# A graph attention kernel: the inverse root between the layers on GpSimd, and the head blocks in a closer order

### Which function is being tuned?

```python
def _gat_layer(x, src, dst, W, b, a, g, beta, N, concat):
    h = x @ W.T + b
    d = W.shape[0]
    s_src = h @ a[:d]
    s_dst = h @ a[d:]
    score = s_src[src] + s_dst[dst]
    e = jnp.exp(-jax.nn.leaky_relu(score, ALPHA))
    h_prime = jax.ops.segment_sum(e[:, None] * h[dst], src, num_segments=N)
    mu = jnp.mean(h_prime, axis=-1, keepdims=True)
    var = jnp.var(h_prime, axis=-1, keepdims=True)
    h_prime = (h_prime - mu) * jax.lax.rsqrt(var + LN_EPS) * g + beta
    return jax.nn.elu(h_prime) if concat else h_prime
...
heads = [_gat_layer(embeds, src, dst, W_heads[i], ..., concat=True) for i in range(H)]
x = jnp.concatenate(heads, axis=1)
out = _gat_layer(x, src, dst, W_out, b_out, a_out, g_out, beta_out, N, concat=False)
```

### Which lines change?

The square root with its epsilon on ScalarE and the reciprocal on VectorE are replaced: VectorE adds 64 times epsilon to the sum of squares, and GpSimd raises the result to the power of minus one half. The missing factor, the root of 64, is multiplied into the gains once. GpSimd scales the two early blocks before the loop. In that loop it scales block n-1 after it has centred block n. ScalarE makes the features of block n-2 ahead of the squares of block n. TensorE's product follows its block's transposes by one block where it was two. VectorE's steps are closer by one block as well.

```diff
@@ gpsimd
+            nc.gpsimd.memset(minus_half[:, :, :], -0.5)
@@
+            def head_scaled(n):
+
+                a, b = HEAD_BLOCKS[n].start, HEAD_BLOCKS[n].stop
+                pool.wait_ge(head_scales, n + 1)
+                link(nc.gpsimd.tensor_tensor(head_var[:, a:b, :], head_var[:, a:b, :], minus_half[:, 0:b - a, :], ALU.pow))
+                for t in HEAD_BLOCKS[n]:
+                    y = work[:, t, :].rearrange("p (h d) -> p h d", h=HEADS)
+                    nc.gpsimd.tensor_tensor(y, y, head_var[:, t, :].unsqueeze(2).to_broadcast([P, HEADS, D]), ALU.mult).then_inc(head_normed, 1)
+
+            for n in range(HEAD_EARLY):
+                head_scaled(n)
             for n in range(HEAD_EARLY, len(HEAD_BLOCKS) + 3):
-                if 2 <= n < len(HEAD_BLOCKS) + 2:
-                    pool.wait_ge(head_scales, n - 1)
-                    for t in HEAD_BLOCKS[n - 2]:
-                        ...
                 if n < len(HEAD_BLOCKS):
                     pool.wait_ge(head_sum, n + 1)
...
+                if HEAD_EARLY < n <= len(HEAD_BLOCKS):
+                    head_scaled(n - 1)
@@ scalar
-            for n in range(HEAD_EARLY):
-                head_deviations(n)
-            for n in range(HEAD_EARLY, len(HEAD_BLOCKS) + 2):
+            for n in range(HEAD_EARLY, len(HEAD_BLOCKS) + HEAD_EARLY):
+                head_features(n - HEAD_EARLY)
                 if n < len(HEAD_BLOCKS):
                     for t in HEAD_BLOCKS[n]:
                         head_square(t)
-                if HEAD_EARLY < n <= len(HEAD_BLOCKS):
-                    head_deviations(n - 1)
-                if n >= 2:
-                    head_features(n - 2)
@@ tensor
-                for n in range(len(HEAD_BLOCKS) + 2):
+                for n in range(len(HEAD_BLOCKS) + 1):
                     if n < len(HEAD_BLOCKS):
                         head_transposes(n)
-                    if n >= 2:
-                        head_dense(n - 2)
+                    if n >= 1:
+                        head_dense(n - 1)
@@ vector
+            def head_scale(n):
+
+                a, b = HEAD_BLOCKS[n].start, HEAD_BLOCKS[n].stop
+                dve.wait_ge(square_used, b)
+                v.tensor_scalar(head_var[:, a:b, :], head_var[:, a:b, :], EPS * D, None, ALU.add).then_inc(head_scales, 1)
@@ in beside_heads
+                    if step == 6:
+                        head_scale(n)
@@
+            link(v.tensor_scalar(cols[:, 0:4], cols[:, 0:4], float(D) ** 0.5, None, ALU.mult))
@@
-            for n in range(HEAD_EARLY, len(HEAD_BLOCKS) + 5):
-                if 2 <= n < len(HEAD_BLOCKS) + 2:
-                    head_scale(n - 2)
+            for n in range(HEAD_EARLY, len(HEAD_BLOCKS) + HEAD_EARLY + 2):
                 if n < len(HEAD_BLOCKS):
                     head_sums(HEAD_BLOCKS[n])
                     head_means(n)
                 if HEAD_EARLY < n <= len(HEAD_BLOCKS):
-                    head_variances(n - 1)
-                if 3 <= n < len(HEAD_BLOCKS) + 3:
-                    head_elu(n - 3)
-                if n >= 5:
-                    for t in HEAD_BLOCKS[n - 5]:
+                    head_squares(HEAD_BLOCKS[n - 1])
+                    head_scale(n - 1)
+                if n < len(HEAD_BLOCKS) + HEAD_EARLY:
+                    head_elu(n - HEAD_EARLY)
+                if n >= HEAD_EARLY + 2:
+                    for t in HEAD_BLOCKS[n - HEAD_EARLY - 2]:
                         dense("2", C, 1, s_src2, tab_2, t)
```

More of the change, by code:

```diff
@@ L103, in build @@
         eps = sb("eps", [P, 1])
+        minus_half = sb("minus_half", [P, 4, HEADS])
         scratch = sb("scratch", [P, 12 * HD])
@@ L329, in build @@
         head_sum = sem("head_sum")
-        head_vars = sem("head_vars")
-        head_std = sem("head_std")
         head_scales = sem("head_scales")
@@ L494, in _ @@
             gather_layer1("1", table_1, W1)
-            for n in range(HEAD_EARLY, len(HEAD_BLOCKS) + 3):
-                if 2 <= n < len(HEAD_BLOCKS) + 2:
-                    pool.wait_ge(head_scales, n - 1)
-                    for t in HEAD_BLOCKS[n - 2]:
-                        y = work[:, t, :].rearrange("p (h d) -> p h d", h=HEADS)
-                        nc.gpsimd.tensor_tensor(y, y, head_var[:, t, :].unsqueeze(2).to_broadcast([P, HEADS, D]), ALU.mult).then_inc(head_normed, 1)
+            def head_scaled(n):
[7 more added lines that the diff above has]
+                head_scaled(n)
+            for n in range(HEAD_EARLY, len(HEAD_BLOCKS) + 3):
                 if n < len(HEAD_BLOCKS):
@@ L1424, in _ @@
             dve.wait_ge(sum_free["1"], GROUPS + 4)
[L1427 to L1431, removed]
             def head_elu(n):
@@ L1439, in head_elu @@
                     v.scalar_tensor_tensor(out=z, in0=exp_block(n, k)[:, 0:w], scalar=-1.0, in1=z, op0=ALU.add, op1=ALU.max).then_inc(z_made, 1)
-            dve.wait_ge(square_used, HEAD_BLOCKS[HEAD_EARLY].start)
-            dve.sem_inc(head_vars, HEAD_EARLY)
-            for n in range(HEAD_EARLY, len(HEAD_BLOCKS) + 5):
-                if 2 <= n < len(HEAD_BLOCKS) + 2:
-                    head_scale(n - 2)
+            for n in range(HEAD_EARLY, len(HEAD_BLOCKS) + HEAD_EARLY + 2):
                 if n < len(HEAD_BLOCKS):
```

### What did one profiled run look like?

One profiled execution on the slowest core, in us unless ns is written; L12 is line 12 of the kernel. 1 busy time (PEld: TensorE's weight loads), 2 busy tenths in 40 slices (PEclk: granted clock), 3 DMA queues, 4 the chain that ended last, 5 costly groups with the idle time before them and its releaser, 6 DMA issues. The chain is left out here.

```text
span 2887.2 us, 46356 instructions
## 1 busy us (share of the span) xinstructions
PE 2251.1 (78%) x14916; PEld 1666.6 (58%) x14916; DVE 1919.1 (66%) x4212; ACT 1735.0 (60%) x5133; POOL 1915.1 (66%) x1999
## 2 busy tenths in 40 slices
PE   7888889888887898666687889888867677777773
PEld 3777778778876888433453444444436555555552
DVE  8998788778775888432265888888886344344346
ACT  2787888788876889333344555555548455555544
POOL 2001777777777777777746777777755677777774
PEclk7999899989986999655598999999988877788776
DMA  2001222222235222222266777777751344443445
GB/s 69 1 14 37 52 52 52 52 52 51 51 50 54 52 51 52 62 52 53 52 95 181 212 208 209 207 207 210 210 99 35 98 107 105 106 106 105 107 100 77
DMA packets 114882, 270.48 MB, mean 94 GB/s; under 512 B 34543, under 2 KB 51670, under 8 KB 114646
## 3 DMA queue, kind: packets, MB, share of 16 engines
q0 software_dynamic: 89088, 245.53, 35.2%
q1 hardware_dynamic: 25558, 21.98, 2.4%
HBM read 250.96 MB, written 16.42 MB: 93 GB/s over the span
## 5 line engine op out<-in xcount | busy, mean ns | idle before, releaser
L425 POOL DMA_INDIRECT rows_near<-table_a,s_idx_S x464 | 459.7, 991 | 194.5 <-issue 110.0
L1148 DVE TENSOR_TENSOR work<-work,bank 128x129 f32 (+2 forms) x928 | 390.3, 421 | 288.2 <-PE bank L807 199.4
L425 POOL DMA_INDIRECT rows_near<-table,s_idx_S x464 | 447.4, 964 | 170.6 <-issue 126.2
L425 POOL DMA_INDIRECT rows_near<-table_b,s_idx_D x464 | 452.5, 975 | 141.4 <-issue 108.2
L425 POOL DMA_INDIRECT given<-table,s_idx_S x464 | 447.6, 965 | 141.7 <-issue 124.4
L807 PE MATMUL bank<-rows_near,oh 128*128 128x129 f32 x1856 | 379.1, 340 | 160.8 <-ACT rows_near L540 129.0
L933 PE MATMUL bank<-scratch,oh 128*128 128x512 f32 x928 | 437.7, 616 | 28.0 <-DVE scratch L1388 28.0
L807 PEld LDWEIGHTS bank<-rows_near,oh 128*128 128x128 f32 x1856 | 293.6, 227 | 233.8 <-ACT rows_near L540 165.8
L637 ACT ACTIVATE e_att<-lrelu 128x32 f32<-128x32 f32 (+1 forms) x232 | 50.4, 217 | 599.6 <-DVE lrelu L1377 599.6
L793 PE MATMUL bank<-rows_near,sort_ring 128*128 128x240 bf16 (+1 forms) x1680 | 321.3, 275 | 66.1 <-ACT sort_ring L528 64.6
L793 PE MATMUL bank<-scratch 128*128 128x240 bf16 (+1 forms) x1680 | 320.3, 274 | 62.4 <-ACT scratch L528 61.3
(11 more groups left out here) (217 smaller groups left out, 4354.9 us busy)
## 6 DMA issues: line engine op xcount, KB each, us to landing
rows_near<-table_a,s_idx_S POOLq DMA_INDIRECT x464, 2.5
rows_near<-table_b,s_idx_D POOLq DMA_INDIRECT x464, 2.5
rows_near<-table,s_idx_S POOLq DMA_INDIRECT x464, 3.6
given<-table,s_idx_S POOLq DMA_INDIRECT x464, 3.7
table<-scratch SPq DMA_DIRECT2D x25, 260.0 KB, 3.0
table<-scratch SPq DMA_DIRECT2D x25, 128.5 KB, 2.9
xs<-in_x SPq DMA_DIRECT2D x1, 3072.0 KB
out_x<-scratch SPq DMA_DIRECT2D x24, 128.0 KB, 1.7
```

The source lines that it names most:

```text
L425: nc.gpsimd.indirect_dma_start(out=to, out_offset=None, in_=table[:, :], in_offset=bass.IndirectOffsetOnAxis(ap=s_idx[order][:, c:c + 1], ...
L1148: v.tensor_add(a, a, psum).then_inc(sum_free[o], 1)
```

### What were the times without the change?

| what | us |
|---|---|
| time of the kernel, median of three runs (3303.80 to 3311.72) | 3304.42 |
| span of the profiled execution | 2887.2 |
| TensorE / VectorE / ScalarE / GpSimd busy in it | 2251.1 / 1919.1 / 1735.0 / 1915.1 |
| last sum of the first attention layer done on VectorE | 2147.3 |
| last exponential of the stage between the layers done on ScalarE | 2229.9 |
| first one-hot of the second attention layer on ScalarE | 2245.25 |
| first gather of the second attention layer on GpSimd | 2248.91 |

### What was expected?

It took a serial ring through TensorE, ScalarE and VectorE as the new bound: first evacuation near 2178, three 19 us turns to 2235, then 9, 5, 8 and 2 us to about 2259, 13 us later: 3317 us, range 3300 to 3338.

### Faster or slower?

Change in run time: +0.78%.

The changed kernel takes 3330.77 us (median of four runs, 3329.64 to 3332.00), the kernel before 3307.47 us beside it (3303.80 to 3311.72): a ratio of 1.0078, 95% interval 1.0063 to 1.0093. It is slower by about 23 us.

The account below looks back on a forecast made before the run.

Parts of the forecast that it names:

- ScalarE sets the pace, and the change takes about 17 us from it: Between the attention layers: ScalarE busy without a gap until 2229.9 us; removing table loads and roots saves about 17 us.
- One serial ring of 16.4 to 19.5 us a block, 19 us taken: Between the attention layers: product, transposes, features, elu, evacuation run serially, 16.4 to 19.5 us, against about 11 to 12.5 before.
- The power costs 2 us and is mostly hidden: On GpSimd between the attention layers: no profile row shows the power; taken as 2 us an operation, mostly hidden in gaps.
- The first evacuation 16 us sooner: After the first attention layer: first evacuation of a product, at 2193.9 us before, was put near 2178.
- The attention layer ends as before: End of the first attention layer: the prediction named no change in its length and gave it no term.
- The sum: Stage between the attention layers: first evacuation, three turns and the remaining work added to about 2259 us, against 2245.25 before.
- 13 us in all, 3317 us: Stage between the attention layers ends about 13 us later, only 3 us at full clock; kernel 3317 us.
- 24 were taken: Behind the fourth block's evacuation: 9 us of product, 5 us for the short last block, 8 and 2 us of products.
- 57 us taken: First to fourth block's evacuation: three turns of 19 us, from near 2178 to 2235 us.
- The strongest way to the other side, a looser ring for about 3282 us: Whole stage: ring looser than read, ScalarE stays the bound, loads come off whole, about 3282 us; chance of faster 0.13.

### Why was the prediction right in its direction and short in size?

In this part the stage is what lies between the last gather of the first attention layer and ScalarE's first one-hot of the second: 119.9 us before and 142.1 us after. A turn is the time from the first evacuation of one block's product banks on VectorE to that of the next block's.

The main cause of the slower kernel is the order of TensorE's product, which now follows its block's transposes by one block where it was two. With the product of block m ahead of the transposes of block m+2, while VectorE still evacuates block m-1 only after the elu of block m+1, each block's product, transposes, features, elu and evacuation run one after another, as a ring: 19.0, 18.9 and 18.0 us a block where it had been 10.5 to 11.6. With the product alone put back two blocks behind, the changed kernel fell from 3330.8 to 3305.9 us; with only that order brought into the kernel before, it rose from about 3303 to 3342.4 us. All the rest of the change together, which is the changed kernel with the product put back, is worth 0.7 us of the stage (119.2 for 119.9) and no time clear of noise (3305.9 beside 3303.2 us).

- **ScalarE sets the pace, and the change takes about 17 us from it.** The loads went as forecast: between the layers ScalarE lost twelve table loads (2 x 7.7 us) and seven roots. That it had been busy without a gap is true from 2158.2 us on; ahead of that it had waited 6.4 us for GpSimd's centring. In the turns the saving was worth nothing, as ScalarE then waited 52.6 us for transposes; and even with the product put back and a multiplication in the power's place, three turns took 35.7 us against 33.0 before. What the loads brought to the earlier first evacuation no run separates from the rest. The Trainium skill, "ScalarE: Activation LUTs", section "What ACT_TABLE_LOAD costs", gives 1283 ns for a load and about 1380 ns of drain with it. The trace agrees on the 1283 ns; the drain does not show: from the end of the last exponential ahead of one load (2215.81 us in the trace before) to the root behind it (2217.12) there are 1.31 us, the load of 1.28 among them.

- **One serial ring of 16.4 to 19.5 us a block, 19 us taken.** This held in each step: 0.7 us to the product, 9.4 of product, 0.6 to the features, 7.5 of features and 0.6 of elu make 18.9 us. The long product was rightly taken: it lasted 8.6 to 9.9 us after its wait of 7.6 to 8.5 us, at a mean granted clock of 0.73 to 0.83, and 7.1 to 7.2 us at a clock of 1.00 in the last blocks of the kernel with the product put back, behind waits of 1.4 us at most. So each wait came with a product 1.5 to 2.7 us longer.

- **The power costs 2 us and is mostly hidden.** The size failed. It takes 5.4 to 5.9 us for a block of four tiles. In the turns it was hidden, but by the luck of the ring: taking it out there saved 0.5 us over three turns, and with the product put back it saved 6.6. Ahead of the turns it was not hidden, as three powers stand ahead of block 2's transposes, which waited 10.0 us for GpSimd. With a multiplication in its place the first evacuation came 5.0 us sooner.

- **The first evacuation 16 us sooner.** It came 11.7 us sooner after the attention layer, 4 us short. The features did come earlier as forecast: the first began 10.9 us after that layer's last sum before, and 0.8 us ahead of it after. The power explains the missing 4 to 5 us: with the multiplication in its place the gain was 16.7 us.

- **The attention layer ends as before.** The sum left this unsaid, and it was a term of 3.4 us: the last gather to the last sum took 25.4 us in place of 22.0. With the cheap multiplication it was 26.2 us, so it is not the power. GpSimd now scales the first two blocks beside VectorE's products of the attention layer, and one group of four such products, shown below, took 2.5 us longer beside it. No run leaves the scaling out there, so its share is read from the trace and not shown by an edit.

- **13 us in all, 3317 us.** Measured were 22.2 us in the stage and 3330.8 us. The missing 9 us are these: 4 of the first evacuation, 3 of the attention layer's end, and 2 in the part behind the fourth block's evacuation, 26.0 us where 24 were taken. The three turns themselves, 57 us taken and 55.9 measured, were not at fault. The other 4 to 5 us up to 3330.8 lie outside the stage: 3 of them in the kernel before, which took 3307.5 us beside the changed one and 3304.4 when the prediction was made.

- **The strongest way to the other side, a looser ring for about 3282 us.** The ring was as tight as it was read. Even with the product put back and a multiplication in the power's place the kernel took 3296.4 us; two of its transposes then waited 19.0 us in all for GpSimd's scaling.

At the end of the attention layer VectorE and GpSimd meet. The timelines of VectorE and of GpSimd in the changed kernel, four products of 128x512 beside the power, and four beside the scaling:

```profile
2458.50 2.55 DVE L1387 TENSOR_TENSOR scratch<-rows_near,e_att 128x512 f32<-128x512 f32 x4
...
2464.07 5.03 DVE L1387 TENSOR_TENSOR scratch<-given,e_att 128x512 f32<-128x512 f32 x4
```

```profile
2458.68 5.84 POOL L501 TENSOR_TENSOR scratch<-scratch,minus_half 128x32 f32<-128x32 f32 x1 [6.65 <-DVE scratch L1335]
2464.60 5.40 POOL L504 TENSOR_TENSOR work<-work,scratch 128x512 f32<-128x512 f32 x4
```

The same four products take 2.55 us while the power runs and 5.03 us while the scaling runs; before, with neither beside them, they took 2.48 to 2.49 us, and four scalings alone on GpSimd 4.04 us. The Trainium skill, "SBUF — State Buffer", section "SBUF: two separate sides", says that a VectorE operation with two SBUF inputs and a GpSimd operation that reads SBUF take a shared port pair as an exclusive lock, and that the later one blocks for the whole instruction. The scaling fits that rule. The power does not: it reads SBUF too, lasts 5.84 us, and the products that ran during it were not held up.

### What carries over to other kernels?

When a pipeline's distance is shortened on one engine, write down the ring of waits through its buffers and count how many blocks one turn of it spans. If the consumer that frees a bank still waits for a later block, shortening the producer's distance by one can stretch the time of a block from 11 to 19 us as here, and no engine need be busy throughout: in the last of the three turns, 18.0 us long, TensorE was busy 10.4 us, ScalarE 7.5, VectorE 5.4 and GpSimd 4.8. Leave the product late; to shorten the evacuation's distance first would open the ring too by the same count, but no run here tried it. And when a bound is taken from one engine (here ScalarE's table loads), look for the ring and for the next engine beside it before counting the gain.

### What did the runs show of the hardware?

- A power on GpSimd, float32, took 5.4 to 5.9 us on 128x32 and 1.64 us on 128x8: 3.8 to 4.2 us for 24 more elements in each partition, or 0.16 to 0.18 us each. A multiplication of 128x32 in its place took 0.25 to 0.69 us, the longer ones beside work of VectorE.
- Beside a power on GpSimd four two-input products of 128x512 on VectorE took 2.55 us, about as long as alone (2.48 to 2.49); beside scalings of 128x512 on GpSimd they took 5.03 us, twice as long.
- A product of 32 instructions on TensorE took 7.1 to 7.2 us at a granted clock of 1.00, with 1.4 us of waiting at most just ahead, and 8.6 to 9.9 us behind a wait of 7.6 to 8.5 us, at a mean granted clock of 0.73 to 0.83.
- The trace before is 417 us shorter than the time of the kernel. Its GpSimd sits idle ahead of its gathers for 648.2 us in all, against 1066.1 us in the full-length trace of the same kernel with the product one block sooner: the same 418 us. Why those waits were shorter stays open. The two traces agree to 0.1 us from the last gather of the first attention layer to the first evacuation, where the program is the same; no full-length trace of the kernel before shows the turns behind that.
